# Row totals as ScalarE biases, and the affine part of the normalised heads on GpSimd

## The diff under test

Row totals are handed to ScalarE as biases: `centre` computes total - 256 x, so the centred rows are 256 times as large; the constants of the variances are scaled to fit. The heads are taken with the opposite sign, and the token's unit step is negative. VectorE's `h_negmean`, `a_negmean`, `scale_heads` and both `limit` instructions are gone. GpSimd multiplies the heads with `ln_g` tile by tile (`multiply_norm`), scales them by the gain tile by tile and adds `ln_b` (`finish_norm`), and forms the two limits. `scale_factors` forms the factor first, and GpSimd's quantising waits for that alone; further waits on `h_scaled`, `a_scaled` and the two maxima are put where the orders now need them.

```diff
 def take_heads(t, o):
-    ... scalar=1.0, ... accum_out=a_sum[:, t:t + 1]).then_inc(emptied[name], 1)
-    dve.wait_ge(emptied[name], o + 1)
-    nc.vector.tensor_scalar(a_negmean[:, t:t + 1], a_sum[:, t:t + 1], -1.0 / E, None, ALU.mult)\
-        .then_inc(a_stat, 1)
+    ... scalar=-1.0, ... accum_out=a_sum[:, t:t + 1]).then_inc(emptied[name], 1)

 def embed(name, d):
...
-    if name == "tok2":
-        dve.wait_ge(emptied[name], d + 1)
-        nc.vector.tensor_scalar(h_negmean[:, :], h_sum[:, :], -1.0 / E, None, ALU.mult).then_inc(h_stat, 1)

-def centre(tiles, src, dst, negmean, done):
+def centre(tiles, src, dst, total, done):
     for t in tiles:
-        nc.scalar.activation(dst(t), src(t), ACT.Identity, bias=negmean[:, t:t + 1]).then_inc(done, 1)
+        nc.scalar.activation(dst(t), src(t), ACT.Identity, bias=total[:, t:t + 1], scale=-SPREAD)\
+            .then_inc(done, 1)

 def scale_factors(small, gain, amax, scales, weight_steps, done, b):
-    nc.vector.tensor_scalar(limit, gain, MAX_FACTOR, None, ALU.mult).then_inc(done, 1)
-    nc.vector.tensor_tensor(top, gain, amax[:, :], ALU.mult).then_inc(done, 1)
-    dve.wait_ge(done, b * 4 + 2)
     nc.vector.scalar_tensor_tensor(out=factor, in0=inverse, scalar=127.0, in1=limit,
                                    op0=ALU.mult, op1=ALU.min).then_inc(done, 1)
+    nc.vector.tensor_tensor(top, gain, amax[:, :], ALU.mult).then_inc(done, 1)
+    dve.wait_ge(done, b * SCALE_STEPS + 2)

-def scale_heads(t, o):
-    if t == 0:
-        dve.wait_ge(a_step, o * A_STEPS + 2)
-    nc.vector.scalar_tensor_tensor(out=attn[:, t, :], in0=attn[:, t, :], scalar=a_small[:, 1, t:t + 1],
-                                   in1=vec("ln_g"), op0=ALU.mult, op1=ALU.mult).then_inc(a_multiplied, 1)
...
-    (5, 0): [(scale_heads, 0, OUTPUT)],
-    (5, 3): [(scale_heads, 2, OUTPUT)],
-    (6, 0): [(scale_heads, 1, OUTPUT)],

+def multiply_norm(o):
+    for t in range(TILES):
+        wait_alone(pool, a_squares_ready, o * TILES + t + 1, passed)
+        tt(attn[:, t, :], attn[:, t, :], vec("ln_g"), ALU.mult).then_inc(a_multiplied, 1)

-def add_norm_bias(o):
-    pool.wait_ge(a_multiplied, o * TILES + TILES)
+def finish_norm(o):
+    wait_alone(pool, a_step, o * A_STEPS + 2, passed)
+    wait_alone(pool, a_multiplied, o * TILES + TILES, passed)
+    for t in range(TILES):
+        last = ts(attn[:, t, :], attn[:, t, :], a_small[:, 1, t:t + 1], 0.0, ALU.mult, ALU.add)
+    last.then_inc(a_scaled_up, 1)
+    pool.wait_ge(a_scaled_up, o + 1)
     tt(attn[:, :, :], attn[:, :, :], vec("ln_b").unsqueeze(1).broadcast_to((P, TILES, E)), ALU.add)\
         .then_inc(a_affine, 1)

 def gain_of_heads(o):
...
+    wait_alone(pool, a_step, o * A_STEPS + 4, passed)
+    ts(a_small[:, 4, :], a_small[:, 3, :], MAX_FACTOR, 0.0, ALU.mult, ALU.add).then_inc(a_step, 1)
```

More of the change, by code:

```diff
@@ L52 @@
 MAGIC = 12582912.0
+SPREAD = float(E)
 VEC = {"tok_b": (0, 256), "ln_g": (256, 512), "ln_b": (512, 768), "bo": (768, 1024), "bv": (1024, 1152)}
@@ L186, in _ @@
             nc.gpsimd.memset(w.decay[:, :], 1.0 - ALPHA)
-            nc.gpsimd.memset(w.unit_step[:, :], 1.0 / 127.0)
+            nc.gpsimd.memset(w.unit_step[:, :], -1.0 / 127.0)
             nc.gpsimd.memset(w.power[:, :], -0.5).then_inc(constants_set, 1)
@@ L286, in attention_stage @@
         h_sum = sb("h_sum", [P, TILES], FP32)
-        h_negmean = sb("h_negmean", [P, TILES], FP32)
         h_centred = sb("h_centred", [P, TILES, E], FP32)
@@ L305, in attention_stage @@
         a_sum = sb("a_sum", [P, TILES], FP32)
-        a_negmean = sb("a_negmean", [P, TILES], FP32)
         attn = sb("attn", [P, TILES, E], FP32)
@@ L332, in attention_stage @@
         average_ready = sem("average_ready")
-        h_stat = sem("h_stat")
         h_centred_ready = sem("h_centred_ready")
@@ L348, in attention_stage @@
         inverse_ready = sem("inverse_ready")
-        a_stat = sem("a_stat")
         a_centred_ready = sem("a_centred_ready")
@@ L354, in attention_stage @@
         a_affine = sem("a_affine")
+        a_scaled_up = sem("a_scaled_up")
         a_scaled = sem("a_scaled")
@@ L360, in attention_stage @@
         block = ctx.enter_context(nc.Block())
-        H_STEPS, A_STEPS, SPLIT_STEPS, SHIFT_STEPS = 2, 4, 4, 5
+        H_STEPS, A_STEPS, SPLIT_STEPS, SHIFT_STEPS = 3, 5, 4, 5
+        SCALE_STEPS = 3
         SAVE_COUNT = 16 * len(Q_RUNS)
@@ L613, in empty @@
                     if t == 0:
+                        act.wait_ge(h_scaled, (b + 1) * SCALE_STEPS)
                         if later:
@@ L641, in centre_heads @@
             def centre_heads(t, o):
-                act.wait_ge(a_stat, o * TILES + t + 1)
-                centre([t], lambda t: attn[:, t, :], lambda t: attn[:, t, :], a_negmean, a_centred_ready)
+                act.wait_ge(emptied[f"back{t}"], o + 1)
+                centre([t], lambda t: attn[:, t, :], lambda t: attn[:, t, :], a_sum, a_centred_ready)
             def square_heads(t, o):
@@ L650, in centre_tokens @@
                 if t == 0:
-                    wait_alone(act, h_stat, d + 1, passed)
+                    wait_alone(act, emptied["tok2"], d + 1, passed)
                     if not isinstance(d, int) or d > 0:
@@ L654, in centre_tokens @@
                 centre([t], lambda t: resid_tile(d, t).rearrange("p a e -> p (a e)"),
-                       lambda t: h_centred[:, t, :], h_negmean, h_centred_ready)
+                       lambda t: h_centred[:, t, :], h_sum, h_centred_ready)
             def square_tokens(t, d):
@@ L760, in take_heads @@
                 nc.vector.scalar_tensor_tensor(
-                    out=attn[:, t, :].rearrange("p (h c) -> p h c", c=D), in0=heads[:, :, 0:D], scalar=1.0,
+                    out=attn[:, t, :].rearrange("p (h c) -> p h c", c=D), in0=heads[:, :, 0:D], scalar=-1.0,
                     in1=sum_inverse[:, :].unsqueeze(2).broadcast_to((P, H, D)), op0=ALU.mult, op1=ALU.mult,
                     accum_out=a_sum[:, t:t + 1]).then_inc(emptied[name], 1)
-                dve.wait_ge(emptied[name], o + 1)
-                nc.vector.tensor_scalar(a_negmean[:, t:t + 1], a_sum[:, t:t + 1], -1.0 / E, None, ALU.mult)\
-                    .then_inc(a_stat, 1)
             def project_out(name, o):
@@ L771, in project_out @@
                 dve.wait_ge(bias_added, o + 1)
+                dve.wait_ge(a_scaled, (o + 1) * SCALE_STEPS)
                 for i, t in enumerate((0, 1) if name == "wo01" else (2,)):
@@ L828, in largest_token @@
                 if t == 0 and (not isinstance(d, int) or d > 0):
-                    dve.wait_ge(h_scaled, d * 4)
+                    dve.wait_ge(h_scaled, d * SCALE_STEPS)
                 largest(t, h_centred, h_amax, h_small[:, 4, :], h_amax_ready, d)
@@ L833, in head_factors @@
                 dve.wait_ge(a_step, o * A_STEPS + A_STEPS)
+                dve.wait_ge(u_amax_ready, (o + 1) * (TILES + 1))
                 scale_factors(a_small, a_small[:, 3, :], u_amax, out_scale[:, :, :], w.step[0:P, WO:WO + 1], a_scaled, o)
@@ L837, in token_factors @@
                 dve.wait_ge(h_step, d * H_STEPS + H_STEPS)
+                dve.wait_ge(h_amax_ready, (d + 1) * (TILES + 1))
                 if not isinstance(d, int) or d > 0:
@@ L933, in gain_of_tokens @@
                 wait_alone(pool, h_squares_ready, c * TILES + TILES, passed)
-                ts(h_small[:, 0, :], h_squares[:, :], (1.0 + LN_EPS) / E, LN_EPS * LN_EPS, ALU.mult, ALU.add)\
+                ts(h_small[:, 0, :], h_squares[:, :], (1.0 + LN_EPS) / E, SPREAD * SPREAD * LN_EPS * LN_EPS, ALU.mult, ALU.add)\
                     .then_inc(h_step, 1)
@@ L937, in gain_of_tokens @@
                 tt(h_small[:, 1, :], h_small[:, 0, :], half_power, ALU.pow).then_inc(h_step, 1)
+                wait_alone(pool, h_step, c * H_STEPS + 2, passed)
+                ts(h_small[:, 2, :], h_small[:, 1, :], MAX_FACTOR, 0.0, ALU.mult, ALU.add).then_inc(h_step, 1)
             def quantise_tokens(c):
-                wait_alone(pool, h_scaled, c * 4 + 4, passed)
+                wait_alone(pool, h_scaled, c * SCALE_STEPS + 1, passed)
                 for t in range(TILES):
@@ L944, in quantise_tokens @@
                 last.then_inc(h_quantised, 1)
+            def multiply_norm(o):
+                for t in range(TILES):
+                    wait_alone(pool, a_squares_ready, o * TILES + t + 1, passed)
+                    tt(attn[:, t, :], attn[:, t, :], vec("ln_g"), ALU.mult).then_inc(a_multiplied, 1)
             def gain_of_norm(o):
-                wait_alone(pool, a_squares_ready, o * TILES + TILES, passed)
-                ts(a_small[:, 0, :], a_squares[:, :], 1.0 / E, LN_EPS, ALU.mult, ALU.add).then_inc(a_step, 1)
+                ts(a_small[:, 0, :], a_squares[:, :], 1.0 / E, SPREAD * SPREAD * LN_EPS, ALU.mult, ALU.add).then_inc(a_step, 1)
                 pool.wait_ge(a_step, o * A_STEPS + 1)
                 tt(a_small[:, 1, :], a_small[:, 0, :], half_power, ALU.pow).then_inc(a_step, 1)
```

(11 more changed lines are left out.)

## The program it belongs to

```python
h = einsum(ewma, W) + b
h = h + attn(_layernorm(h))             # (x - m) / sqrt(v + eps)
...
def bitlinear(x, w, b):                 # used for q, k, v and the output projection
    xn = rmsnorm(x)
    xq = act_quant(xn)                  # scale = 127 / max(max|x|, 1e-5), per row
    return xq @ weight_quant(w).T + b
...
out = layernorm(out, ln_g, ln_b)        # attention's heads, 256 channels per token
return bitlinear(out, wo, bo)
```

## The kernel as it stood

| what | value |
|---|---|
| time, median of 3 runs | 1916.51 us (1914.69 to 1916.63) |
| the profiled execution: its own time, its span | 1918.3 us, 1916.4 us |
| busy: PE, DVE, ACT, POOL | 84%, 81%, 72%, 50% of the span |
| VectorE maxima (L717), 1536 of them | 789.5 us busy, 541 ns each |
| GpSimd idle before L949, waiting for the squares of ScalarE | 187.3 us |

### Profiler output for the unedited kernel

How to read it: one execution, slowest core, us unless ns; L and a number is a source line. 1 busy time by engine, 2 the same in 40 slices (tenths; PEclk the granted TensorE clock), 3 DMA queues, 4 the chain that set the end, 5 groups by cost and what they waited for, 6 DMA issues and landing times. The chain is left out here.

```text
span 1916.4 us, 38288 instructions
## 1 busy us (share of the span) xinstructions
PE 1609.9 (84%) x10466; PEld 939.2 (49%) x10466; DVE 1555.5 (81%) x3877; ACT 1384.6 (72%) x2893; POOL 954.5 (50%) x1518
## 2 busy tenths in 40 slices
PE   0489999999999999999999999999838878777776
PEld 0244455445554444454455554454325656655665
DVE  4378888888888888888888888888538888888885
ACT  2248778787787777877877778877747777777774
POOL 1345555655656565656655656555324343433342
PEclk9999999999999999999999999999969999999998
DMA  3223323333233333333332333333000000001001
GB/s 138 77 80 102 101 78 101 86 93 107 79 98 88 90 98 92 90 96 90 90 100 79 90 96 90 91 95 88 20 33 17 29 28 24 24 26 30 24 24 33
DMA packets 115014, 139.57 MB, mean 73 GB/s; under 512 B 8581, under 2 KB 101349, under 8 KB 114466
## 3 DMA queue, kind: packets, MB, share of 16 engines
q1 hardware_dynamic: 114978, 139.15, 26.2%
HBM read 68.81 MB, written 70.31 MB: 73 GB/s over the span
## 5 line engine op out<-in xcount | busy, mean ns | idle before, releaser
L717 DVE TENSOR_REDUCE maxima<-maxima_ps 125x1 f32<-125x375 f32 x1536 | 789.5, 541 | 120.9 <-PE maxima_ps L528 116.3
L594 ACT ACTIVATE probs<-scores_ps 125x750 f32<-125x750 f32 x768 | 589.7, 791 | 88.5 <-PE scores_ps L545 85.6
L528 PE MATMUL maxima_ps<-k_stack,q_stack 96*125 96x375 bf16 x1536 | 542.6, 360 | 94.5 <-DVE maxima L717 73.9
L528 PEld LDWEIGHTS maxima_ps<-k_stack,q_stack 96*125 96x125 bf16 x1536 | 209.0, 136 | 478.2 <-DVE maxima L717 356.3
L545 PE MATMUL scores_ps<-q_stack,k_stack 99*125 99x375 bf16 x1536 | 378.2, 328 | 3.0 <-ACT probs L594 1.8
L561 PE MATMUL heads_ps<-probs,values 125*32 125x375 f32 x3072 | 324.3, 494 | 0.0
L1330 POOL TENSOR_SCALAR f_product_ints<-f_product,f_product_small 125x1024 f32<-125x1024 f32 x96 | 108.0, 1125 | 264.4 <-DVE f_product_small L1264 264.4
L545 PEld LDWEIGHTS scores_ps<-q_stack,k_stack 99*125 99x125 bf16 x1536 | 208.1, 138 | 33.1 <-ACT probs L594 7.2
L1123 PE MATMUL gate_up_ps<-f_gu,f_x_ints_t 128*125 128x512 bf16 x768 | 183.9, 382 | 1.0 <-ACT f_x_ints_t L1198 0.6
L1143 PE MATMUL down_ps<-f_down,f_product_t 128*125 128x256 bf16 x768 | 102.7, 277 | 57.5 <-DVE f_result L1271 56.2
L1249 DVE SCALAR_TENSOR_TENSOR f_product<-gate_up_ps,f_gate_up_scale,f_silu 125x512 f32<-125x512 f32 x192 | 135.4, 745 | 16.8 <-ACT f_silu L1186 12.0
(11 more groups left out here) (134 smaller groups left out, 2755.4 us busy)
## 6 DMA issues: line engine op xcount, KB each, us to landing
q_stack<-q_scratch SPq DMA_DIRECT2D x64, 562.5 KB, 4.7
q_scratch<-parts SPq DMA_DIRECT2D x64, 281.2 KB, 3.2
k_stack<-k_scratch SPq DMA_DIRECT2D x64, 281.2 KB, 5.2
q_scratch<-parts SPq DMA_DIRECT2D x64, 187.5 KB, 3.9
out<-f_result SPq DMA_DIRECT2D x32, 375.0 KB
k_scratch<-parts SPq DMA_DIRECT2D x32, 281.2 KB, 3.3
x_sb<-x SPq DMA_DIRECT2D x32, 187.5 KB, 4.6
k_scratch<-parts SPq DMA_DIRECT2D x32, 187.5 KB, 3.9
```

The lines of the kernel that those rows point to most:

```text
L528: nc.tensor.matmul(maxima_ps[0:P, u % 2, 0:T], q_stack[parity][0:ROWS, head, tile_cols(t)], k_stack[parity][0:ROWS, head // 2, :], start=T ...
L594: nc.scalar.activation(probs[:, n % TILES, 2 * k:2 * k + 2, :], scores_ps[0:P, k, :, 0:T], ACT.Exp, scale=float(D) ** -0.5).then_inc(probs ...
L717: nc.vector.tensor_reduce(maxima[:, t, head:head + 1], maxima_ps[0:P, u % 2, 0:T], axis=AX.X, op=ALU.max)\
```

## Forecast, written ahead of the run

VectorE's fixed order, waiting for GpSimd, holds TensorE and ScalarE: some 2.1 us later at the factors, less about 0.46 and perhaps 0.4 us, leaves 1.2 us for each of 32 items, 38 us: 1955 us, range 1912 to 1982.

## On the chip

The edit cost 3.1% of the run time.

The changed kernel takes 1974.66 us (median of 4 runs, 1961.99 to 1983.41) beside 1915.6 us for the kernel before: a ratio of 1.0311 with an interval of 1.0247 to 1.0374, so 59 us slower. The profiled execution took 1983.41 us, with a span of 1981.5 us; it is the longest of the four, 9 us above the median. The forecast was 1955 us, slower.

What follows compares the result with a forecast made beforehand.

Steps and rivals of the forecast that it cites:

- VectorE's freed time turns into a wait: At the maxima of the heads, VectorE's 2 us freed before that point becomes a wait for GpSimd's addition.
- the addition ends 1.7 us later: GpSimd after the squares: third multiplication 0.61 us plus scalings 1.45 us, less 0.35 us it had waited for VectorE.
- the factors 2.1 us later: VectorE's factors of the heads: GpSimd's power moves 1.7 us, the limit adds 0.20 us and a hand-over of about as much.
- 0.86 us off for negative means and hand-overs: Saved ahead of the squares: three negative means, about 0.46 us, and perhaps 0.4 us of shorter hand-overs.
- 1.2 us an item, 38 us: Net delay left in the attention stage for each of 32 items, 38 us for the kernel.
- a small gain against a small limit: Outside the affine part: about 0.46 us from negative means, against a 0.20 us limit and a hand-over of about as much.
- VectorE's saved time shows: GpSimd's chain is reached so much earlier that VectorE's 2.3 us shows for half: about 1880 us; faster had chance 0.16.

Runs made afterwards that it cites:

- the three kernels without GpSimd's addition: Kernel before with ln_g multiplied on GpSimd, gain and ln_b on VectorE: 1912.39 us; changed kernel so split, limits on VectorE: 1896.05 us; that with squares half a step earlier: 1881.04 us.

## Afterwards

### Why the prediction was right, and where it fell short

The changed kernel is 59 us slower because it lengthens GpSimd's chain from the last squares of the heads to their factors by 1.6 us an item. VectorE and TensorE stand behind that chain in fixed order, and behind TensorE's waits its granted clock falls to half. That a longer chain is enough was shown on the kernel before: with three idle instructions put into GpSimd's chain, 2.0 us an item, and nothing else changed, it took 1984.6 us instead of 1915.4 us. About 37 us are the longer chain at full clock, and about 22 us the clock: with idle matmuls in both of TensorE's waits the changed kernel kept the granted clock at 1.00 from 200 to 1200 us and took 1952.3 us instead of 1974.7 us.

- The prediction said that VectorE's freed time turns into a wait, since it already came to the maxima of the heads just after GpSimd's addition. That held: a wait of about 1.3 us in each of 23 items, 29.1 us in all, where there was none.
- It said that the addition ends 1.7 us later, by the third multiplication and three scalings, and the factors 2.1 us later, by a limit too. The parts were right: 0.72 us, 1.39 us and 0.20 us. The sum was too high: in the mean the addition came 1.1 us later and the factors 1.6 us. Two things were left out. The addition had waited 0.63 us for VectorE in the mean, not the 0.35 us of the one item read. And GpSimd's split of the keys got shorter once VectorE's multiplications no longer ran beside it: its first instruction took 0.52 instead of 0.72 us, its last 0.91 instead of 1.10 us. The kernel before with these multiplications left out showed the same, 0.52 and 0.90 us.
- It took 0.86 us off for negative means and hand-overs and so came to 1.2 us an item, 38 us. At full clock an item took 41.50 us, which is 1.06 us more than before and 1.36 us more than before with idle matmuls in TensorE's wait at the factors, and the kernel was 37 or 39 us slower. So the net was well sized, but by luck in part: the delay was 1.5 to 1.6 us instead of 2.1 us, and what came back 0.25 to 0.5 us instead of 0.86 us, and the two errors cancel.
- The term that was missing is the clock; the prediction counted what TensorE's waits last, and nothing for what follows them. In one item read from the trace TensorE waited 2.15 us for the split row maxima and 1.68 us for VectorE at the factors; then the granted clock was 0.50 from 618 to 624 us, with 27 matmuls in six microseconds against 43 in the next six. In 16 of 24 items half clock began behind the first of these waits already, and in 8 at the factors. The mean granted clock fell from 0.981 to 0.945. That the clock has a price of its own was shown on the changed kernel with the affine part (gain, `ln_g` and `ln_b`) back as before: eight useless matmuls in TensorE's wait left VectorE's wait as it was and took the time from 1940.8 to 1898.8 us. The Trainium skill ("TensorE: Matmul & The Clock Gate", "What's actually happening") says that the throttled clock is the default and that activity releases it; the trace agrees in kind, with 0.50 behind the waits and 1.00 where they are filled.
- The prediction did not name the wait that grew most, TensorE's own for the split row maxima, 0.24 to 2.15 us in the item read, though that split stands right behind the addition in GpSimd's order. This wait counts: with the affine part alone moved, half clock began behind it in 22 of 24 items, VectorE hardly waited at the factors (4.5 us in all), and the kernel still lost 42 us. It cannot be saved by itself, however: with affine part and split put ahead of the split of the keys, the waits for addition and split vanished, all of them came back at the factors (3.57 us), and the kernel took 2045.4 us. What must get shorter is the whole chain.
- The rest of the change was taken for a small gain against a small limit. With the affine part back on VectorE, it lost 25 us, all of it behind the factors, where the half clock is; and putting only the two limits of 0.20 us back on VectorE in the changed kernel gave back 21 to 26 us (1949.0 us). So a size was off here: 0.4 us an item, 13 us in all, cost nearly twice what they last. The two halves together (42 us for the affine part alone, 25 us for the rest) are a little more than the 59 us of the whole.
- The prediction named one way to a faster kernel, that VectorE's saved time shows. That was possible: with the three multiplications left out and nothing put in their place the kernel took 1881.3 us, 34 us less. GpSimd's share of the work takes more than that back: 0.72 us for a multiplication and 0.48 us for a scaling, against 0.62 us for one VectorE instruction that does both.

How the 22 us of the clock divide between the two waits of TensorE stays open, since both were filled at once. The filling costs some TensorE time itself, as it brought the kernel before no gain (1913.5 us), so 22 us is more likely too little than too much; that is argued, not measured.

### What to carry to other kernels

Before work goes from a busy engine to an idle one, follow the chain that the idle engine stands in: GpSimd was 50% busy on average and worked almost without a pause for the 14 us at whose end two other engines waited. A wait of TensorE can cost more than it lasts when the clock falls behind it, so read the granted clock next to every such wait, in many items and not in one, and look for small instructions at the end of the chain: two limits of 0.20 us were worth over 20 us. If work must go over, send what fits into idle time and fuse the rest: the multiplication on GpSimd while it waits, gain and bias in one VectorE instruction, and the squares behind them moved up, took the kernel to 1881.0 us.

### What the runs showed of the hardware that was not expected

- TensorE's granted clock halved behind single waits of 1 to 2 us in a stage where TensorE was busy for some 90% of the time, but not behind each: at the factors in 6 of 25 items of the kernel before, with waits of 0.9 to 1.06 us, and in 20 of 24 items with all of the change but the affine part, with waits of about 1.5 us. In the three kernels without GpSimd's addition TensorE's waits between 200 and 1200 us were at most 0.80 us, and the clock stayed at 1.00.
- Useless matmuls made a kernel faster: 1940.8 to 1898.8 us.
- Where VectorE's multiplications of the heads (two tensor operands) ran beside GpSimd's split of the keys in the kernel before, one of the two took longer: in one item GpSimd's first instruction took 0.81 us and VectorE's 0.48 us, in the next item 0.52 and 0.83 us. With the multiplications left out GpSimd's took 0.52 us in every item.
- A GpSimd multiplication of two operands on 125x256 took 0.72 us, a GpSimd instruction with one operand and per-row scalars 0.48 us, about as long as VectorE's instruction with two operands and a scalar at its shortest (0.47 us; 0.62 us in the mean). The Trainium skill ("GPSIMD Engine Reference", "Engine selection") says that GpSimd is about twice as slow as VectorE for two inputs and roughly at line rate for one. These rows agree in kind; 0.72 against 0.47 us is less than a factor of 2.
